# Attention of a graph network on one Trainium2 core: two chunks share a PSUM bank and one load, and the unpaired ones go to the end

## The chip, the cores and the metric

The kernel runs on one core of one Trainium2 chip. The time is that of the device for one execution of the whole program, in microseconds (us); several executions are timed and their median is taken. One further execution is profiled, and that one gives the trace.

## The reference

Two layers over a graph of 3125 nodes with 256 features and 50000 edges, sorted by `dst` in the input. The first layer is attention with 16 heads; the second sums neighbours' rows and ends in a GRU cell. Both end in a layer norm. The part that the change touches is the weighted sum of the first layer, `s` being the edge's source node and `t` its destination:

```
attn = _segment_softmax(compat, s, n)          # exp(compat - max of the segment) / (sum of the segment)
msg = (v[t] * attn[..., None]).reshape(e, DIM) # e = 50000, DIM = 256, 16 heads of 16
out = jax.ops.segment_sum(msg, s, num_segments=n)
```

## The kernel before

The nodes are cut into `NT` = 25 tiles of 128. The edges lie sorted by source in a DRAM table `rows` (512 floats each, the first 256 of them the value `v`). The edges of one tile are read in chunks of 128 rows; a tile has as many chunks as it needs, its last one running over into the next tile's edges. There are `J` = 416 chunks in all; `s.start_of[0]` holds each chunk's first row, `s.tile_of[0]` and `s.base[0]` its tile, and `s.relS` for each of its 128 edges the place of the source node in the tile (outside 0 to 127, where the edge belongs to another tile). The stages run one after the other with a barrier between them: constants, keys, count, starts, schedule, exchange (sorts the edges and writes `rows`), scores, softmax, attend, norm, neighbours, gru.

The change is in `stage_attend`, with a preparation in `slots()` of `stage_exchange`. For each chunk attend does this:

- **SyncE** (SP) loads 128 rows of 256 floats into `val`, one DMA for each chunk, the first row out of a register. `val` is a ring of four groups of `G` = 8 chunks; a group is loaded when the group four before has been weighted (`weighted`). Its loop has 32 chunks (`FOUR`) and begins with a load of 32 registers.
- **GpSimd** (POOL) multiplies the rows by the exponentials `s.score`, two chunks to an instruction (`msg`, a ring of two groups). It may be 16 chunks ahead of TensorE.
- **ScalarE** copies the exponentials beside each message (the softmax's denominator) and makes the one-hot matrices of the odd chunks, each by a Square and a Relu.
- **VectorE** (DVE) makes the one-hot matrices of the even chunks (`onehot`), one group ahead, and adds each finished chunk from PSUM to `s.acc`, at the tile's place, which it has in a register. Its loop has 16 chunks (`TWO`) and begins with a load of 16 registers.
- **TensorE** (PE) multiplies one-hot by message, 128 x 128 by 128 x 272 in float32, each chunk into a PSUM bank of its own (`ps[q]`, eight of them). One such product stands in the trace as two matmuls and two weight loads.

In what follows a pair is an even chunk and the odd one after it, and a turn is the end of one pass of an engine's loop and the start of the next.

## Time and profile before

| | us |
|---|---|
| median of 3 runs | 2083.64 (2082.47 to 2088.14) |
| the profiled execution's own time | 2089.05 |
| its span, first to last instruction | 2087.3 |
| attend: first load, first product, last addition (start) | 1079.2, 1092.5, 1347.0 |
| VectorE busy over the span | 1408.7 (67%) |
| TensorE busy over the span | 1448.9 (69%) |
| GpSimd busy over the span | 1072.5 (51%) |

Busy time is that of the engine's compute instructions. Instructions that only handle registers, wait, branch or issue a DMA aren't counted as busy: an engine that does nothing else shows 0. PE, PEld, DVE, ACT, POOL and SP are TensorE's matmuls, its weight loads, VectorE, ScalarE, GpSimd and SyncE; a q behind a name is the engine's instruction queue.

### The profile page before, as it was taken

Reading aid. Unit: us, or ns where it says so; the run is one execution under the profiler, and the core shown is the slowest. Engines: PE = TensorE matmul, PEld = TensorE weight load, DVE = VectorE, ACT = ScalarE, POOL = GpSimd, SP = SyncE. Lnnn points to the kernel's source line nnn. Section 1 sums busy time; section 2 is a strip of 40 time slices with the busy share of each in tenths; the row PEclk is TensorE's granted clock in tenths of the full one; section 3 lists DMA queues with packets and bytes.
Section 4 is the critical chain, followed back from the end, with each engine's and each line's share of the span. In section 5 each row is a group of like instructions: output and inputs, shape, how many; then the busy total and the mean of one; then the engine's idle time right before and its main releaser. Section 6 shows DMA issues by size and latency. Waiting matters only on the chain. (4 is left out here: it accounts for less than half of the span.)

```text
span 2087.3 us, 37718 instructions
## 1 busy us (share of the span) xinstructions
PE 1448.9 (69%) x6734; PEld 830.2 (40%) x6746; DVE 1408.7 (67%) x4166; ACT 640.5 (31%) x1402; POOL 1072.5 (51%) x1066
## 2 busy tenths in 40 slices
PE   1882556666666736888439888607888887888896
PEld 0331334333333425666326555403434433343453
DVE  4886545454545326999988989977556666565487
ACT  1761445444454421220126555400000000000243
POOL 3002577777777760000018888607777777777000
PEclk9995788888888875665559999957878889887898
DMA  5522788888888538999126776523333333334101
GB/s 118 143 80 67 248 313 283 300 292 297 293 292 291 219 112 299 331 313 323 47 70 209 212 221 212 165 86 114 104 105 105 104 106 104 105 105 96 24 26 37
DMA packets 248939, 363.83 MB, mean 174 GB/s; under 512 B 62423, under 2 KB 192240, under 8 KB 248804
## 3 DMA queue, kind: packets, MB, share of 16 engines
q0 software_dynamic: 53248, 156.99, 22.1%
q1 hardware_dynamic: 145330, 128.38, 20.2%
q10 hardware_dynamic: 50226, 76.90, 12.5%
q8 instruction: 55, 0.90, 0.2%
q14 instruction: 80, 0.66, 0.1%
HBM read 243.85 MB, written 124.89 MB: 177 GB/s over the span
## 5 line engine op out<-in xcount | busy, mean ns | idle before, releaser
L1190 POOL DMA_INDIRECT rows<-exchange_row,exchange_idx x416 | 426.0, 1024 | 162.9 <-issue 119.2
L1882 POOL DMA_INDIRECT neighbours_nbr<-h_rows,src_of x416 | 395.1, 950 | 179.1 <-issue 69.2
L1692 POOL TENSOR_TENSOR attend_msg<-attend_val,scores_or_h 128x512 f32<-128x512 f32 x208 | 213.6, 1060 | 348.6 <-DMA attend_val<-rows 336.8
L1919 PE MATMUL neighbours_nb_ps<-neighbours_nbr,neighbours_oh 128*128 128x272 f32 x832 | 303.5, 481 | 93.1 <-DMA neighbours_nbr<-h_rows,src_of 42.7
L1099 ACT ACTIVATE exchange_row<-exchange_psV 128x512 f32<-128x512 f32 x416 | 223.5, 604 | 304.0 <-DMA rows<-exchange_row,exchange_idx 160.4
L1175 PE MATMUL exchange_psV<-tab,exchange_hot 128*128 x1248 | 310.1, 371 | 0.0
L1971 DVE TENSOR_TENSOR acc<-acc,neighbours_nb_ps 128x272 f32 x416 | 179.1, 431 | 174.7 <-PE neighbours_nb_ps L1919 173.8
L1738 PE MATMUL attend_att_ps<-attend_msg,attend_oh 128*128 128x272 f32 x832 | 222.4, 417 | 46.9 <-DVE acc L1771 28.8
L1919 PEld LDWEIGHTS neighbours_nb_ps<-neighbours_nbr,neighbours_oh 128*128 128x128 f32 x832 | 153.8, 213 | 224.9 <-DVE neighbours_nbr L1957 172.1
L1456 PE MATMUL scores_psQ<-tab,scores_hot 128*128 x1248 | 176.8, 278 | 65.5 <-DVE scores_hot L1466 36.6
L1172 PE MATMUL exchange_psV<-parts,exchange_A6T 111*128 111x256 bf16 x416 | 128.7, 309 | 95.5 <-ACT exchange_row L1099 93.7
L1738 PEld LDWEIGHTS attend_att_ps<-attend_msg,attend_oh 128*128 128x128 f32 x832 | 142.4, 190 | 126.8 <-DVE acc L1771 86.9
L1456 PEld LDWEIGHTS scores_psQ<-tab,scores_hot 128*128 128x128 bf16 x1248 | 129.2, 107 | 109.9 <-issue 76.3
L1175 PEld LDWEIGHTS exchange_psV<-tab,exchange_hot 128*128 x1248 | 135.1, 108 | 75.6 <-issue 26.9
L1771 DVE TENSOR_TENSOR acc<-acc,attend_att_ps 128x272 f32 x416 | 161.0, 426 | 0.9 <-PE attend_att_ps L1738 0.4
L1955 DVE TENSOR_SCALAR neighbours_oh<-iota,relD 128x128 f32<-128x128 f32 x424 | 129.1, 304 | 33.3 <-PE neighbours_nb_ps L1919 19.0
L1939 ACT ACTIVATE gh<-neighbours_nb_psG 128x512 f32 x26 | 15.5, 597 | 381.8 <-PE neighbours_nb_psG L1906 381.8
L1754 DVE TENSOR_SCALAR attend_oh<-iota,by_source 128x128 f32<-128x128 f32 x212 | 97.1, 459 | 25.6 <-PE attend_att_ps L1738 25.5
L1906 PE MATMUL neighbours_nb_psG<-neighbours_wh,neighbours_hT 128*128 128x512 f32 (+1 forms) x208 | 111.7, 671 | 0.0
L1219 DVE SCALAR_TENSOR_TENSOR by_source<-scores_or_h,src_f,before 128x128 f32<-128x128 int16 x400 | 111.3, 346 | 0.4 <-DMA scores_or_h<-keyT 0.4
L1957 DVE TENSOR_SCALAR neighbours_nbr<-iota,type_of 128x16 f32<-128x16 f32 x424 | 107.6, 254 | 0.0
L1226 DVE TENSOR_TENSOR exchange_V<-scores_or_h,exchange_V 128x400 bf16<-128x400 f32 x25 | 21.3, 853 | 119.6 <-ACT exchange_V L1078 119.6
(316 smaller groups left out, 1979.2 us busy)
## 6 DMA issues: line engine op xcount, KB each, us to landing
attend_val<-rows SPq DMA_DIRECT2D x416, 128.0 KB
scores_kq<-rows ACTq DMA_DIRECT2D x208, 128.0 KB, 4.6
scores_kq<-rows SPq DMA_DIRECT2D x208, 128.0 KB, 3.6
scores_hot<-slotT SPq DMA_DIRECT2D x26, 512.0 KB
scores_or_h<-loT ACTq DMA_DIRECT2D x22, 512.0 KB
scores_or_h<-keyT ACTq DMA_DIRECT2D x22, 512.0 KB, 6.2
exchange_hot<-loD ACTq DMA_DIRECT2D x22, 512.0 KB, 5.9
exchange_rec_in<-planes SPq DMA_DIRECT2D x416, 2.0 KB
```

Of the source, the lines that this page charges most:

```text
L1099: act.activation(row[:, j % RING, :], psV[j % 4][:, :], ACT.Copy).then_inc(evicted, 1)
L1172: pe.matmul(ps[:, DIM:ROW], A6T[:, bass.ds(c, P)], s.parts[0:A6, 0:2 * DH], start=True, stop=False, skip_group_check=True)
L1175: last = pe.matmul(ps[:, 0:DIM + DH], chunk, s.tab[:, bass.ds(t, 1), a, 0:DIM + DH], start=False, stop=(a == 2), skip_group_check=True)
L1190: pool.indirect_dma_start(out=s.rows, out_offset=bass.IndirectOffsetOnAxis(ap=idx[:, j // G % 4, j % G:j % G + 1], axis=0), in_=row[:, j % ...
L1456: last = pe.matmul(psQ[r % BANKS][:, j % QUAD, :], hot[:, b % 3, j % SPAN * P:(j % SPAN + 1) * P], s.tab[:, bass.ds(t, 1), a, DIM + DH:], ...
L1692: pool.tensor_tensor(msg[:, half, q:q + 2, 0:DIM].rearrange("p g (h d) -> p g h d", h=H), val[:, group, q:q + 2, :].rearrange("p g (h d) - ...
L1738: pe.matmul(ps[q][:, 0:UW], oh[:, half, q, :], msg[:, half, q, :], start=True, stop=True).then_inc(summed, 1)
L1771: dve.tensor_tensor(acc[:, bass.ds(t, 1), :], acc[:, bass.ds(t, 1), :], ps[q][:, None, 0:UW], ALU.add).then_inc(added, 1)
L1882: pool.indirect_dma_start(out=nbr[j % TWO][:, 0:DIM], out_offset=None, in_=s.h_dram, in_offset=bass.IndirectOffsetOnAxis(ap=s.src_of[:, j: ...
L1919: pe.matmul(ps[q % 4][:, 0:LW], oh[:, half, q, :], nbr[half * G + q][:, :], start=True, stop=True).then_inc(summed, 1)
L1955: dve.tensor_scalar(oh[:, slot, q, :], s.iota[:, :], s.relD[:, bass.ds(n + q, 1)], None, ALU.is_equal).then_inc(oh_made, 1)
L1971: dve.tensor_tensor(s.acc2[:, bass.ds(t, 1), :], s.acc2[:, bass.ds(t, 1), :], ps[q % 4][:, None, 0:LW], ALU.add).then_inc(added, 1)
```

## The change

Chunks 2m and 2m+1, where they belong to the same tile, start 128 rows apart. So:

- SyncE loads both with one DMA of 256 rows (an odd chunk's own first row is no longer used). `rows` gets 128 more rows at its end, which one more DMA fills in the constants stage.
- TensorE adds the two products in one PSUM bank (`start` on the even, `stop` on the odd one), and VectorE adds the bank to `s.acc` once for both.
- An odd chunk whose tile isn't that of the even one before it (`twin` is 0) gets an all-zero one-hot in the main loop, by its entry in `minus`. It is done by itself behind the loop: a list `s.lone` of one entry for each tile but the first (24 in all; a tile whose first chunk has an even number gets an entry that adds nothing) is made in `slots()` by ten small instructions of VectorE. The 24 chunks are then worked one by one, each engine with its registers loaded in groups of eight, and SyncE loading one register more for each.
- VectorE's one-hots read `s.iota_b` (0 to 127 in two bytes) in the place of `s.iota` (four bytes). Their output stays float32.

```
             @block.sync, main loop
-                        for q in range(G):
+                        for q in range(0, G, 2):
                             at = sp.snap(first[group * G + q], min_val=0, max_val=E)
-                            sp.dma_start(val[:, group, q, :], s.rows[bass.ds(at, P), 0:DIM]).then_inc(val_in[group], 16)
+                            sp.dma_start(val[:, group, q:q + 2, :], s.rows[bass.ds(at, 2 * P), 0:DIM]
+                                         .rearrange("(k p) f -> p k f", p=P)).then_inc(val_in[group], 16)
             behind it
+                for group in range(LONE // G):
+                    sp.load(chunk, s.lone[0][0:1, 1 + group * G:1 + (group + 1) * G])
+                    sp.wait_ge(weighted, J + group * G + G)
+                    for q in range(G):
+                        c = sp.snap(chunk[q], min_val=0, max_val=J - 1)
+                        sp.load(first[q:q + 1], s.start_of[0][0:1, bass.ds(c, 1)])
+                        at = sp.snap(first[q], min_val=0, max_val=E)
+                        sp.dma_start(val[:, group, q, :], s.rows[bass.ds(at, P), 0:DIM]).then_inc(val_in[group], 16)
             @block.tensor
-                            pe.wait_ge(added, g + q + 1)
-                            pe.matmul(ps[q][:, 0:UW], oh[:, half, q, :], msg[:, half, q, :], start=True,
-                                      stop=True).then_inc(summed, 1)
+                            pe.matmul(ps[half * 4 + q // 2][:, 0:UW], oh[:, half, q, :], msg[:, half, q, :], start=(q % 2 == 0),
+                                      stop=(q % 2 == 1)).then_inc(summed, 1)
             @block.vector
-                dve.tensor_scalar(minus, s.relS[:, 0:J], -1.0, None, ALU.mult).then_inc(negated, 1)
+                dve.tensor_tensor(twin[:, :], tiles[:, :, 0], tiles[:, :, 1], ALU.is_equal).then_inc(zeroed, 1)
+                dve.scalar_tensor_tensor(out=twin[:, :], in0=by_two(s.relS[:, 0:J])[:, :, 1], scalar=1.0, in1=twin[:, :],
+                                         op0=ALU.add, op1=ALU.mult).then_inc(zeroed, 1)
+                dve.tensor_scalar(by_two(minus)[:, :, 1], twin[:, :], -1.0, 1.0, ALU.mult, ALU.add).then_inc(negated, 1)
                 def onehot(n, slot, q):
-                    dve.tensor_scalar(oh[:, slot, q, :], s.iota[:, :], s.relS[:, bass.ds(n + q, 1)], None,
+                    dve.tensor_scalar(oh[:, slot, q, :], s.iota_b[:, :], s.relS[:, bass.ds(n + q, 1)], None,
                                       ALU.is_equal).then_inc(even_made, 1)
-                        for q in range(G):
-                            if q % 2 == 0:
-                                onehot(g + G, 1 - half, q)
+                        for q in range(0, G, 2):
+                            onehot(g + G, 1 - half, q)
-                            dve.wait_ge(summed, g + q + 1 + TWO)
+                            dve.wait_ge(summed, g + q + 2 + TWO)
             behind it
+                for group in range(LONE // G + 1):
+                    if group < LONE // G:
+                        dve.load(slot, s.lone[1][0:1, 1 + group * G:1 + (group + 1) * G])
+                    for q in range(G):
+                        if group < LONE // G:
+                            c = dve.snap(slot[q], min_val=0, max_val=J)
+                            dve.wait_ge(summed, J + group * G + q + 1)
+                            dve.tensor_scalar(oh[:, group % 2, q, :], s.iota_b[:, :], s.relS[:, bass.ds(c, 1)], None,
+                                              ALU.is_equal).then_inc(lone_made, 1)
+                        if group:
+                            k = (group - 1) * G + q
+                            dve.wait_ge(summed, J + k + 1 + TWO)
+                            acc = s.acc[k % 2]
+                            dve.tensor_tensor(acc[:, k + 1, :], acc[:, k + 1, :], ps[k % G][:, 0:UW], ALU.add).then_inc(added, 1)
```

The order of the instructions at three places. On VectorE, inside the loop of attend, this is one pair before (`L1754` the one-hot, `L1771` an addition; ISA and REGISTER_ALU handle registers):

```order
L1753 REGISTER_ALU
L1754 ISA
L1754 TENSOR_SCALAR attend_oh<-iota,by_source 128x128
L1766 ISA
L1771 ISA
L1771 TENSOR_TENSOR acc<-acc,attend_att_ps 128x272
L1766 ISA
L1769 REGISTER_ALU
L1771 ISA
L1771 TENSOR_TENSOR acc<-acc,attend_att_ps 128x272
```

And this is the same pair of the change (`L1814` the one-hot, `L1831` the addition):

```order
L1813 REGISTER_ALU
L1814 ISA
L1814 TENSOR_SCALAR attend_oh<-iota_b,by_source 128x128
L1826 ISA
L1829 REGISTER_ALU
L1831 ISA
L1831 TENSOR_TENSOR acc<-acc,attend_att_ps 128x272
```

One addition of the two is gone, and the one-hot reads the two-byte copy; nothing else moved.

On SyncE, behind the loop of attend, the change has this for the first lone chunks (`lone` is the list, `start_of` the chunks' first rows):

```order
L1702 TENSOR_LOAD lone
L1705 ISA
L1706 TENSOR_LOAD start_of
L1707 ISA
L1708 DMA attend_val<-rows 128x256
L1705 ISA
L1706 TENSOR_LOAD start_of
L1707 ISA
L1708 DMA attend_val<-rows 128x256
```

Each of the 24 lone loads stands behind a register load of its own; before, the loop's last DMA was SyncE's last work of the stage.

On VectorE, behind the loop of attend, the second group of lone chunks begins so, the first having had eight one-hots alone:

```order
L1837 TENSOR_LOAD lone
L1842 ISA
L1842 TENSOR_SCALAR attend_oh<-iota_b,by_source 128x128
L1849 TENSOR_TENSOR acc<-acc,attend_att_ps 128x272
L1842 ISA
```

In all there are 24 such one-hots and 24 such additions, which come after the main loop's last addition.

## Rows read from the trace of the kernel before

**Rows 1.** The page: span, busy time of each engine.

```profile
span 2087.3 us, 37718 instructions
PE 1448.9 (69%) x6734; PEld 830.2 (40%) x6746; DVE 1408.7 (67%) x4166; ACT 640.5 (31%) x1402; POOL 1072.5 (51%) x1066
```

**Rows 2.** Attend by windows: busy us (instructions) of each engine, granted clock, DMA share, GB/s.

```profile
1150.00:1200.00 50.00, 43.62 (x165) 27.46 (x163) 44.84 (x124) 29.72 (x94) 43.17 (x43) 1.00 0.70 212
1200.00:1250.00 50.00, 44.12 (x166) 27.90 (x166) 44.80 (x125) 29.57 (x93) 41.39 (x41) 1.00 0.72 220
```

**Rows 3.** SyncE's loads by line, then by time: start, us, count in two passes.

```profile
L1681 SPq DMA_DIRECT2D attend_val<-rows x416: 332/333/883, 1079.2 to 1331.1; - x139
...
1119.45 19.85 SPq L1681 DMA_DIRECT2D attend_val<-rows  x33
...
1138.96 19.84 SPq L1681 DMA_DIRECT2D attend_val<-rows  x33
...
1197.49 8.39 SPq L1681 DMA_DIRECT2D attend_val<-rows  x16
```

**Rows 4.** Who waited for whom, 1094 to 1340 (GpSimd) and 1100 to 1340 (others).

```profile
POOL attend_msg L1692 <- DMA attend_val<-rows: 27.0, 24, 2.4
POOL attend_msg L1692 <- PE attend_att_ps L1738: 11.0, 14, 2.4
...
PEld attend_att_ps L1738 <- DVE acc L1771: 85.6, 173, 2.0
...
DVE attend_oh L1754 <- PE attend_att_ps L1738: 24.5, 24, 1.1
```

**Rows 5.** GpSimd's multiplications by line (min/median/max ns, starts), then a run of eight.

```profile
L1692 POOL TENSOR_TENSOR attend_msg<-attend_val,scores_or_h x208: 1053/1060/1068, 1085.7 to 1337.2; 128x512 f32<-128x512 f32 x104
...
1098.15 6.14 POOL L1692 TENSOR_TENSOR attend_msg<-attend_val,scores_or_h 128x512 f32<-128x512 f32 x6 [0.39 <-PE attend_att_ps L1738]
...
1184.47 8.18 POOL L1692 TENSOR_TENSOR attend_msg<-attend_val,scores_or_h 128x512 f32<-128x512 f32 x8 [2.42 <-PE attend_att_ps L1738]
```

**Rows 6.** VectorE's one-hots and additions by line: min/median/max ns, starts.

```profile
L1754 DVE TENSOR_SCALAR attend_oh<-iota,by_source x212: 274/400/1145, 1091.8 to 1346.5; 128x128 f32<-128x128 f32 x106
...
L1771 DVE TENSOR_TENSOR acc<-acc,attend_att_ps x416: 421/425/440, 1094.6 to 1347.0; 128x272 f32 x139
```

**Rows 7.** VectorE in order of time: beside a busy GpSimd, over a turn, beside an idle one.

```profile
1199.26 0.40 DVE L1754 TENSOR_SCALAR attend_oh<-iota,by_source 128x128 f32<-128x128 f32 x1
1199.58 0.77 DVE L1771 TENSOR_TENSOR acc<-acc,attend_att_ps 128x272 f32 x2
1200.27 0.40 DVE L1754 TENSOR_SCALAR attend_oh<-iota,by_source 128x128 f32<-128x128 f32 x1
1200.59 0.77 DVE L1771 TENSOR_TENSOR acc<-acc,attend_att_ps 128x272 f32 x2
1202.40 0.29 DVE L1754 TENSOR_SCALAR attend_oh<-iota,by_source 128x128 f32<-128x128 f32 x1 [1.03 <-PE attend_att_ps L1738]
...
1343.78 0.28 DVE L1754 TENSOR_SCALAR attend_oh<-iota,by_source 128x128 f32<-128x128 f32 x1
1343.97 0.78 DVE L1771 TENSOR_TENSOR acc<-acc,attend_att_ps 128x272 f32 x2
1344.67 0.28 DVE L1754 TENSOR_SCALAR attend_oh<-iota,by_source 128x128 f32<-128x128 f32 x1
```

**Rows 8.** A turn that ended badly, in order of time, and TensorE's pace.

```profile
1328.81 0.76 PEld L1738 LDWEIGHTS attend_att_ps<-attend_msg,attend_oh 128*128 128x128 f32 x4 [0.26 <-DVE acc L1771]
1330.03 2.08 POOL L1692 TENSOR_TENSOR attend_msg<-attend_val,scores_or_h 128x512 f32<-128x512 f32 x2 [0.69 <-PE attend_att_ps L1738]
...
1330.12 1.05 DVE L1754 TENSOR_SCALAR attend_oh<-iota,by_source 128x128 f32<-128x128 f32 x1 [1.02 <-PE attend_att_ps L1738]
...
1331.57 0.19 PEld L1738 LDWEIGHTS attend_att_ps<-attend_msg,attend_oh 128*128 128x128 f32 x1 [2.01 <-DVE acc L1771]
...
1340.89 3.93 PE L1738 MATMUL attend_att_ps<-attend_msg,attend_oh 128*128 128x272 f32 x16 [0.93 <-DVE acc L1771]
```

**Rows 9.** Register loads by line: sixteen, eight and one register.

```profile
L1760 DVEq TENSOR_LOAD <-tile_of x26: 1096/1101/1150, 1092.0 to 1338.8; - x26
...
L1388 SPq TENSOR_LOAD <-start_of x26: 520/528/715, 787.6 to 986.2; - x26
...
L2219 SPq TENSOR_LOAD <-unsorted x1: 475/475/475, 15.6 to 15.6; - x1
```

**Rows 10.** VectorE, other lines: instructions that mix two-byte and four-byte elements.

```profile
L660 DVE TENSOR_SCALAR skip<-schedule_left,pcol x1: 435/435/435, 177.9 to 177.9; 128x416 f32<-128x416 f32 x1
...
L664 DVE TENSOR_SCALAR okS<-schedule_left,pcol x1: 436/436/436, 179.1 to 179.1; 128x416 bf16<-128x416 f32 x1
...
L1303 DVE TENSOR_SCALAR scores_or_h<-scores_or_h x25: 424/434/684, 711.0 to 742.0; 128x416 bf16<-128x416 f32 x25
```

**Rows 11.** In order of time: the start of attend, and DMAs of 128 and 3072 rows.

```profile
11.48 0.53 SPq L142 DMA_DIRECT2D rows<-constants_pad  x1
...
1085.99 5.72 DVE L1749 MEMSET acc<- 128x6800 f32 x1 [1.36 <-issue]
1091.75 2.97 DVE L1754 TENSOR_SCALAR attend_oh<-iota,by_source 128x128 f32<-128x128 f32 x5
...
1348.64 0.40 SPq L1795 DMA_DIRECT2D norm_x_rows<-in_x  x1
```

**Rows 12.** VectorE in the exchange stage, in order of time: one of `slots()`, the first of scores.

```profile
707.75 0.19 DVE L1286 TENSOR_TENSOR scores_or_h<-scores_or_h 128x25 f32<-128x25 f32 x1
...
787.23 0.06 DVE L1493 MEMSET pen<- 128x1 bf16 x1 [30.68 <-PEq L81]
```

More of the change, by code:

```diff
@@ L142, in _ @@
                 sp.dma_start(s.rows[E:EPAD, :], pad[:, :]).then_inc(pads, 16)
+                sp.dma_start(s.rows[EPAD:EPAD + P, :], pad[:, :]).then_inc(pads, 16)
                 sp.dma_start(s.planes[None, :, E:EPAD], pad_planes[:, :, :]).then_inc(pads, 16)
-                sp.wait_ge(pads, 32)
+                sp.wait_ge(pads, 48)
             @block.gpsimd
@@ L962, in stage_exchange @@
         few = lambda a, dt=F32: words[:, 3 * J + a * NT:3 * J + (a + 1) * NT].bitcast(dt)
+        own = words[0:1, 3 * J + 8 * NT + 2 * P:3 * J + 13 * NT + 2 * P].rearrange("p (a t) -> p a t", a=5)
+        odd, odd_i = own[:, 0:3, :], own[:, 3:5, :].bitcast(I32)
         slotT = words[0:QJ, 3 * J + 8 * NT:3 * J + 8 * NT + 2 * P].bitcast(BF16)
@@ L1656, in stage_attend @@
 def stage_attend(nc, s):
+    LONE = NT - 1
     with ExitStack() as ctx:
@@ L1664, in stage_attend @@
         off = sb("off", [P, 2, P], F32)
+        twin = sb("twin", [P, J // 2], F32)
+        lone_made = sem("lone_made")
         minus = s.validS
@@ L1688, in _ @@
                         g, half = i + group * G, group % 2
-                        pool.wait_ge(val_in[group], i * 4 + 16 * G)
+                        pool.wait_ge(val_in[group], i * 2 + 8 * G)
                         for q in range(0, G, 2):
@@ L1695, in _ @@
                                                ALU.mult).then_inc(weighted, 2)
+                chunk = [pool.alloc_register(f"att_lone{q}") for q in range(G)]
+                for group in range(LONE // G):
+                    pool.load(chunk, s.lone[0][0:1, 1 + group * G:1 + (group + 1) * G])
+                    pool.wait_ge(val_in[group], J * 2 + 16 * G)
+                    for q in range(G):
+                        c = pool.snap(chunk[q], min_val=0, max_val=J - 1)
+                        pool.wait_ge(summed, J + group * G + q + 1)
+                        pool.tensor_tensor(msg[:, group % 2, q, 0:DIM].rearrange("p (h d) -> p h d", h=H),
+                                           val[:, group, q, :].rearrange("p (h d) -> p h d", h=H),
+                                           s.score[:, bass.ds(c, 1), :].rearrange("p g h -> p (g h)")[:, :, None]
+                                           .to_broadcast([P, H, DIM // H]), ALU.mult).then_inc(weighted, 1)
             @block.scalar
@@ L1721, in _ @@
                                            scale=-1.0).then_inc(odd_made, 1)
+                chunk = [act.alloc_register(f"att_lone{q}") for q in range(G)]
+                for group in range(LONE // G):
+                    act.load(chunk, s.lone[0][0:1, 1 + group * G:1 + (group + 1) * G])
+                    act.wait_ge(summed, J + group * G + G)
+                    for q in range(G):
+                        c = act.snap(chunk[q], min_val=0, max_val=J - 1)
+                        act.activation(msg[:, group % 2, q, DIM:UW], s.score[:, bass.ds(c, 1), :].rearrange("p g h -> p (g h)"),
+                                       ACT.Copy).then_inc(copied, 1)
             @block.tensor
@@ L1728, in _ @@
                     for group in range(4):
-                        g, half, g_half = i + group * G, group % 2, n * TWO + group * (G // 2)
+                        g, half, pair = i + group * G, group % 2, n * TWO + group * (G // 2)
                         pe.wait_ge(copied, g + G)
@@ L1732, in _ @@
                             if q % 2 == 0:
-                                pe.wait_ge(even_made, g_half + q // 2 + 1)
+                                pe.wait_ge(even_made, pair + q // 2 + 1)
+                                pe.wait_ge(added, pair + q // 2 + 1)
                             else:
-                                pe.wait_ge(odd_made, g_half + q // 2 + 3)
+                                pe.wait_ge(odd_made, pair + q // 2 + 3)
                             pe.wait_ge(weighted, g + q // 2 * 2 + 2 + FOUR)
-                            pe.wait_ge(added, g + q + 1)
-                            pe.matmul(ps[q][:, 0:UW], oh[:, half, q, :], msg[:, half, q, :], start=True,
-                                      stop=True).then_inc(summed, 1)
+                            pe.matmul(ps[half * 4 + q // 2][:, 0:UW], oh[:, half, q, :], msg[:, half, q, :], start=(q % 2 == 0),
+                                      stop=(q % 2 == 1)).then_inc(summed, 1)
+                for k in range(LONE):
+                    pe.wait_ge(copied, J + k + 1)
+                    pe.wait_ge(lone_made, k + 1)
+                    pe.wait_ge(weighted, J + k + 1 + FOUR)
+                    pe.wait_ge(added, J // 2 + k + 1)
+                    pe.matmul(ps[k % G][:, 0:UW], oh[:, k // G % 2, k % G, :], msg[:, k // G % 2, k % G, :], start=True,
+                              stop=True).then_inc(summed, 1)
             @block.vector
@@ L1758, in _ @@
                     onehot(0, 0, q)
-                with chunks(dve, J, TWO) as i:
+                with dve.Fori(0, J // TWO) as n:
+                    i, pair = dve.snap(n * TWO), dve.snap(n * G)
                     dve.load(tile, s.tile_of[0][0:1, bass.ds(i, TWO)])
@@ L2158, in build @@
     dram = lambda n, sh, dt: nc.dram_tensor(n, sh, dt, kind="Internal").ap()
-    s.rows = dram("rows", (EPAD, ROW), F32)
+    s.rows = dram("rows", (EPAD + P, ROW), F32)
     s.planes = dram("planes", (4, EPAD), F32)
@@ L2181, in build @@
         s.src_of = sb("src_of", [P, J + TWO], I32)
+        s.lone = [sb(f"lone{k}", [1, NT], I32) for k in range(2)]
         s.type_of = sb("type_of", [P, J + G], F32)
```

27 lines of the change are left out of this document (23 added, 4 removed).

## The prediction, made before the change was run

> **What bounds attend now.** The whole change, but for small pieces, is in one stage of some 268 of the 2087.3 us [rows 1]. I read its windows first: no engine is full. VectorE is busy 44.8 of 50 us, TensorE 44, GpSimd 41 to 43, and the DMA engines at 0.70 to 0.72 [rows 2]. The waits then name a chain: TensorE waited 85.6 us for VectorE, GpSimd 27.0 us for the loads and 11.0 us for TensorE [rows 4]. The one engine that no busy column shows is SyncE, whose DMA issues don't count. By time it shows: a pass of 32 loads takes 1138.96 - 1119.45 = 19.51 us, and in mid-pass 16 loads follow each other in 8.39 us, 0.524 each, without a gap in which SyncE could have waited [rows 3]. 32 x 0.524 is 16.8; the other 2.7 us are the turn with its load of 32 registers. So **SyncE's issuing sets the pace: 13 passes x 19.51 = 253.6 us**, and the first and last load are indeed 251.9 us apart [rows 3]. For 16 chunks that is 9.76 us.
>
> What stands right behind it:
> - **GpSimd.** 208 multiplications; in a run of eight they start (8.18 - 1.06) / 7 = 1.017 us apart [rows 5]: 8.14 us for 16 chunks.
> - **VectorE.** Beside an idle GpSimd a one-hot takes 0.28 and a pair (one-hot, two additions) 0.89. Beside a busy one the one-hot takes 0.40 and the pair 1.01 to 1.02, which is GpSimd's step, not VectorE's own [rows 7]. The maximum is 1145 ns, a whole multiplication, while GpSimd's 208 stay within 1053 to 1068 [rows 6, 5]. Right before the loop five one-hots in a row took 2.97 us [rows 11]. I read this as: VectorE's one-hot is let in only where one of GpSimd's instructions ends, **one one-hot to a multiplication**, and it is always VectorE that waits. Each turn costs VectorE another 1.1 us (2.13 between one-hots for 1.02), the load of 16 registers [rows 7, 9]. Beside a GpSimd that never stops, 16 chunks take VectorE nine steps of 1.017, 9.15 us.
> - **TensorE.** 16 matmuls (4 pairs) in 3.93 us [rows 8], under 1 us a pair: 7.9 us.
>
> **The change, part by part.**
>
> *One load for two chunks.* A DMA of 3072 rows held SyncE for 0.40 us, one of 128 rows for 0.53 [rows 11]: the issue doesn't grow with the rows. A pass becomes 16 x 0.524 + 2.7 = 11.1 us where it was 19.51. SyncE is out. The transfers: 212 GB/s at a share of 0.70 [rows 2] make some 300 at full share; GpSimd's step asks for 256 KB in 1.017 us, 258 GB/s, a share of 0.86. It holds, and the ring is three groups (12 us) deep, against 4 x 0.524 for the issue and 2.3 for landing (first load 1079.2, eight issues of 0.524, first multiplication 1085.7 [rows 3, 5]). Cost on the path: nothing.
>
> *One addition less for a pair.* A pair of additions takes 0.77 [rows 7], so a pair of chunks needs VectorE 0.89 - 0.39 = 0.50 to 0.67 us of its own instead of 0.89. But if the one-hot waits for GpSimd's next ending, the time saved becomes waiting: beside a busy GpSimd the pair still takes 1.017. This is the step on which the answer hangs.
>
> On this the Trainium skill ("SBUF — State Buffer", Who interferes with whom) says that a VectorE instruction in a two-port mode and a GpSimd instruction exclude each other for the whole instruction, and that whoever starts first wins. By it GpSimd should at times wait up to 0.28 us for a one-hot; the trace shows GpSimd never longer than 1068 ns, so the sum leaves that out. By the page alone 212 waits of 0.28 would be 59 us.
>
> *The two-byte copy.* Four-byte to two-byte output took 436 ns where four-byte to four-byte took 435, and the mixed kind `L1303` shows both 424 and 684 ns, so mixing doesn't rid an instruction of the wait for GpSimd [rows 10]. I put this edit at 0; its other bound is rival B. The skill ("Vector Engine (DVE) Microarchitecture Reference", 5.1 Performance modes) makes the two-port mode for one source depend on where the operands lie and not on their type, which gives the same 0.
>
> *The main loop.* GpSimd is free to run at 8.14 us for 16 chunks, VectorE follows at 9.15. At the start VectorE is four pairs behind GpSimd; TensorE and GpSimd tolerate about seven (eight slots, less the 1.3 us from a one-hot's end to the multiplication that its pair's product frees: 1328.81 to 1330.03, 1.22, plus the start [rows 8]). So three turns are paid by the lead; then GpSimd has to stand. Worked through from such a stand (a one-hot ends at 0): GpSimd starts at 1.3, and until then VectorE makes two more one-hots unhindered, at 0.67 and 1.34; then one per step, 2.5, 3.5, 4.5, 5.5, 6.5; the turn puts the ninth at 8.6. GpSimd stands 0.4 us for it. The next turn finds no such gain, and the 17th one-hot ends at 18.2, GpSimd again standing, 1.5 us. Two loops of VectorE take 18.2 us where GpSimd alone takes 16.3: **0.95 us lost per turn**. Of 26 passes 22 turns pay it: 20.9 us.
> GpSimd's last end: the eleventh multiplication starts at 1098.15 [rows 5], plus 0.75 for the two more instructions in the preparation of `minus` (each about 0.4, as `L660` [rows 10]), plus 197 x 1.017 + 1.06 = 201.4, gives 1300.3; plus 20.9: **1321.2**, before 1337.2 + 1.06 = 1338.3.
>
> *The drain.* VectorE and TensorE are then some seven pairs behind, at just under 1 us each: 7 us (before, from 1338.3 to 1347.4: 9.1 us).
>
> *The lone chunks.* All of VectorE's part comes behind its main loop: 24 one-hots at 0.28 to 0.32 and 24 additions at 0.39: 7.7 + 9.3 = 17.0; three loads of eight registers, 0.6 each (SyncE's take 0.53 [rows 9]): 1.8. Together **18.8 us**, 21 to 22 if the one-hots wait for GpSimd here too. SyncE's lone loads cost about 1.0 us each (register load 0.475, issue 0.53 [rows 9, 11]), 25 us with the group loads, but they may begin 24 chunks (12 us) before GpSimd's end; the last lands some 16 us behind it, TensorE and VectorE are through 22 us behind it: less than the 7 + 18.8 of VectorE, so hidden.
>
> *The rest.* The pad's DMA: +0.5 us [rows 11], with the other engines standing. Ten instructions in `slots()`, about 0.2 each: 2 us at 706, in a stage at whose end VectorE stands for 30.7 us [rows 12]: 0, at most 2.
>
> Sum: attend ends at 1321.2 + 7 + 18.8 = 1347.0 and ended at 1347.4; with the pad 0.1 us. On the profiled execution that is 2089.1 again; it was 5.4 us above the median of the runs, and as a difference it goes onto the median: 2083.64 + 0, about **2083.5**.
>
> **The rivals**, as differences. A measurement of this kernel tells 0.3%, 6.3 us, from nothing.
> - **A, what the sum says: no change (0.43).** The issue bound goes, the one-hot's wait for GpSimd takes its place at some 9.1 us for 16 chunks, and the lone chunks give back the 17 us that the loop gained. Range -6 to +6.
> - **B, the loop goes at GpSimd's pace (0.31).** Either the two-byte source takes the one-hot off GpSimd's port, or VectorE's shorter pair lets it catch up in small gaps. Without any standing GpSimd ends at 1300.3, the stage 22 us later (SyncE's lone loads then count): 1322.3, -24.6 us, 2059. With 0.4 us lost per turn: 1300.3 + 8.8 + 7 + 18.8 = 1334.9, -12 us, 2071.5. Against it: the rows of mixed types and the five one-hots in 2.97 us.
> - **C, the waits fall in step (0.26): slower.** In [rows 8] GpSimd started 0.09 us before VectorE's one-hot, which then took 1.05, and TensorE stood 2.01 us. With GpSimd always released by the pair that VectorE has just made possible, two successive steps add up to 1.3 + 1.14 = 2.44, 1.22 a pair, and 16 chunks take 10.0 us. It decides from 9.4 us for 16 chunks on (22 x 0.29 = 6.3). If all loops do so: 22 x 0.9 = +20, 2103; half of them +10, 2094; the lone chunks at 22 us add 3. For it: all three engines are tight once the lead is spent. Against it: each standing of GpSimd lets VectorE catch up.
>
> **The numbers.** The likeliest is A, 2083.5; its own range 2077 to 2090. For 8 in 10 I take 2065 to 2096, which leaves out the outer half of B and the worst of C. Faster 0.31, same 0.43, slower 0.26.
>
> **What would show it.** SyncE's loads: 208, with waits between groups. GpSimd's wait for loads gone, its wait for TensorE some 20 us or more where it was 11. One-hots with a median of about 0.6 to 0.8 us (they wait longer, coming earlier), a pair still every 1.02 us. The last multiplication of the main loop at about 1321, the last addition at 1347, with some 19 us of lone work after the main one. I am wrong in A's step if the one-hot's median is near 0.3 beside a busy GpSimd (then B), or if GpSimd's starts alternate between 1.0 and 1.4 (then C); wrong in the tail if loop end to stage end is far from 26 us.

## The result, and the profile after

The changed kernel takes 2065.01 us (median of 4 runs, 2063.61 to 2069.35); the kernel before took 2084.02 (median of 4, 2082.47 to 2088.14). The ratio is 0.9907, 95% interval 0.9887 to 0.9927: 19.0 us faster, which is the loop at GpSimd's pace (rival B), not the "no change" that I forecast. It lies outside the 2077 to 2090 of my sum, and just inside the lower end of my 8 in 10 (2065), which I had put there for half of B. The profiled execution is one of 2064.68 us.

The page of the changed kernel, and attend by the same two windows as in [rows 2]:

```profile
span 2062.9 us, 36712 instructions
...
PE 1460.1 (71%) x6794; PEld 843.4 (41%) x6794; DVE 1403.6 (68%) x4018; ACT 644.7 (31%) x1426; POOL 1081.0 (52%) x1090
```

```profile
1150.00:1200.00 50.00, 50.00 (x198) 33.33 (x198) 50.00 (x100) 34.77 (x110) 50.00 (x50) 1.00 0.80 257
1200.00:1250.00 50.00, 50.00 (x198) 33.40 (x199) 50.00 (x100) 35.52 (x112) 50.00 (x50) 1.00 0.82 257
```

GpSimd, VectorE and TensorE now all show 50.00 of 50 us. A column that is full doesn't say that its engine is the bound. The instructions by line tell them apart (min/median/max ns of one, first and last start), beside [rows 3], [rows 5, 6] and [rows 9]:

```profile
L1698 SPq DMA_DIRECT2D attend_val<-rows x208: 372/373/1250, 1075.7 to 1281.8; - x104
...
L1708 SPq DMA_DIRECT2D attend_val<-rows x24: 332/333/350, 1284.6 to 1309.4; - x24
...
L1719 POOL TENSOR_TENSOR attend_msg<-attend_val,scores_or_h x208: 1051/1070/1077, 1082.1 to 1295.1; 128x512 f32<-128x512 f32 x104
L1730 POOL TENSOR_TENSOR attend_msg<-attend_val,scores_or_h x24: 616/620/636, 1296.1 to 1315.9; 128x256 f32<-128x256 f32 x24
...
L1814 DVE TENSOR_SCALAR attend_oh<-iota_b,by_source x212: 273/748/1093, 1088.9 to 1301.2; 128x128 f32<-128x128 bf16 x106
L1842 DVE TENSOR_SCALAR attend_oh<-iota_b,by_source x24: 274/296/694, 1303.8 to 1317.4; 128x128 f32<-128x128 bf16 x24
...
L1831 DVE TENSOR_TENSOR acc<-acc,attend_att_ps x208: 422/425/439, 1091.9 to 1301.5; 128x272 f32 x104
L1849 DVE TENSOR_TENSOR acc<-acc,attend_att_ps x24: 423/429/434, 1307.7 to 1320.4; 128x272 f32<-128x272 f32 x24
...
L1821 DVEq TENSOR_LOAD <-tile_of x26: 1096/1102/1145, 1089.1 to 1295.2; - x26
```

GpSimd's 208 multiplications run from 1082.1 to 1295.1: 213.0 us for 207 steps, 1.029 on average, 1.017 but for the beginning (251.5 us in [rows 5]). That is its own pace, and the waits behind the beginning (who waited for whom, 1094 to 1330; us, times, longest) say so:

```profile
PEld attend_att_ps L1784 <- POOL attend_msg L1719: 48.7, 187, 0.4
...
POOL attend_msg L1730 <- DMA attend_val<-rows: 6.4, 2, 4.8
...
POOL attend_msg L1719 <- PE attend_att_ps L1784: 1.0, 2, 0.8
```

In the loop GpSimd waits 1.0 us for TensorE and nothing for loads ([rows 4]: 11.0 and 27.0), and TensorE waits for GpSimd where it waited for VectorE. From the first load to the end of the last addition attend takes 245.2 us (1075.7 to 1320.9) after 268.2 (1079.2 to 1347.4): 23.0 less. With the pad's 0.5 back that leaves 22.5, against 19.0 by the medians and 15 to 24 by the interval of the ratio. The starts of attend lay between 1073.5 and 1079.2 in all the executions below, so stages are compared from their own start.

### The profile page after: what moved, and what is told of

It reads as the page before. It is cut to its first block and busy times, and to the rows that moved or that the text cites. A ratio compares the mean times of both kernels' runs of the same rounds, so it can differ in the third digit from the quotient of the medians.

```text
span 2062.9 us, 36712 instructions
## 1 busy us (share of the span) xinstructions
PE 1460.1 (71%) x6794; PEld 843.4 (41%) x6794; DVE 1403.6 (68%) x4018; ACT 644.7 (31%) x1426; POOL 1081.0 (52%) x1090
## 5 line engine op out<-in xcount | busy, mean ns | idle before, releaser
L1996 PE MATMUL neighbours_nb_ps<-neighbours_nbr,neighbours_oh 128*128 128x272 f32 x832 | 297.5, 475 | 86.8 <-DMA neighbours_nbr<-h_rows,src_of 36.7
L1784 PE MATMUL attend_att_ps<-attend_msg,attend_oh 128*128 128x272 f32 x832 | 211.8, 415 | 17.4 <-DVE attend_oh L1814 17.4
L1814 DVE TENSOR_SCALAR attend_oh<-iota_b,by_source 128x128 f32<-128x128 bf16 x212 | 153.1, 724 | 1.1 <-PE attend_att_ps L1784 0.9
L1983 PE MATMUL neighbours_nb_psG<-neighbours_wh,neighbours_hT 128*128 128x512 f32 (+1 forms) x208 | 123.0, 730 | 0.0
L1175 PEld LDWEIGHTS exchange_psV<-parts,exchange_A6T 111*128 x416 | 44.4, 107 | 139.7 <-issue 124.6
```

The costliest lines, as they stand in the source:

```text
L1175: pe.matmul(ps[:, DIM:ROW], A6T[:, bass.ds(c, P)], s.parts[0:A6, 0:2 * DH], start=True, stop=False, skip_group_check=True)
L1784: pe.matmul(ps[half * 4 + q // 2][:, 0:UW], oh[:, half, q, :], msg[:, half, q, :], start=(q % 2 == 0), stop=(q % 2 == 1)).then_inc(summed, 1)
L1814: dve.tensor_scalar(oh[:, slot, q, :], s.iota_b[:, :], s.relS[:, bass.ds(n + q, 1)], None, ALU.is_equal).then_inc(even_made, 1)
L1996: pe.matmul(ps[q % 4][:, 0:LW], oh[:, half, q, :], nbr[half * G + q][:, :], start=True, stop=True).then_inc(summed, 1)
```

## The experiments

Each kernel's ratio is to the kernel before, run beside it. "Multiplications" is from the first start to the last of GpSimd's 208 in the loop, "attend" from the first load to the end of the last addition, both from the profiled execution. e7_before_256 and e9_no_lone have no lone chunks: e9_no_lone leaves their messages out, and e7_before_256 gives the odd chunk of a pair of two tiles the rows behind the even one's, so their times count and their sums don't.

| kernel | median us | ratio, 95% interval | multiplications us | attend us |
|---|---|---|---|---|
| before | 2084.02 | | 251.5 | 268.2 |
| changed | 2065.01 | 0.9907 (0.9887 to 0.9927) | 213.0 | 245.2 |
| e1_iota_f32 | 2066.54 | 0.9924 (0.9897 to 0.9951) | 211.8 | 245.1 |
| e2_load_twice | 2066.19 | 0.9916 (0.9889 to 0.9944) | 213.1 | 245.1 |
| e3_load_four | 2065.56 | 0.9917 (0.9890 to 0.9944) | 213.3 | 245.8 |
| e4_iota_psum | 2062.25 | 0.9903 (0.9875 to 0.9930) | 213.0 | 242.4 |
| e5_load_half | 2063.43 | 0.9916 (0.9889 to 0.9942) | 214.6 | 246.2 |
| e6_load_quarter | 2100.82 | 1.0091 (1.0071 to 1.0110) | 243.8 | 281.6 |
| e7_before_256 | 2067.60 | 0.9932 (0.9916 to 0.9949) | 233.9 | 251.2 |
| e8_after_128 | 2108.78 | 1.0130 (1.0113 to 1.0147) | 251.6 | 288.5 |
| e9_no_lone | 2043.84 | 0.9811 (0.9790 to 0.9833) | 213.5 | 226.2 |
| e10_lone_start | 2067.66 | 0.9921 (0.9902 to 0.9941) | 213.6 | 245.0 |
| e11_tail_split | 2063.32 | 0.9900 (0.9880 to 0.9920) | 213.4 | 242.8 |
| e12_tail_psum | 2058.76 | 0.9878 (0.9857 to 0.9899) | 212.8 | 239.8 |

**The two halves of the main change apart.** First the loads alone in the kernel before:

```diff
-                        for q in range(G):
+                        for q in range(0, G, 2):
                             at = sp.snap(first[group * G + q], min_val=0, max_val=E)
-                            sp.dma_start(val[:, group, q, :], s.rows[bass.ds(at, P), 0:DIM]).then_inc(val_in[group], 16)
+                            sp.dma_start(val[:, group, q:q + 2, :], s.rows[bass.ds(at, 2 * P), 0:DIM]
+                                         .rearrange("(k p) f -> p k f", p=P)).then_inc(val_in[group], 16)
```

> The kernel before with the loads of 256 rows alone (banks, additions and one-hots as before; the odd chunk of a pair whose chunks are of different tiles gets the rows that follow the even one's, so those messages are wrong). Theory (GpSimd, VectorE and SyncE each have a limit close by): SyncE's 9.76 us for 16 chunks are gone, and VectorE holds it next, since its one-hot and two additions are 0.27 + 0.85 = 1.12 us beside a pair of GpSimd's 1.017, and its queue needs 8.3: 9.0 to 9.7 us for 16 chunks, 2063 to 2081 us. Rival (the loads alone were the bound, VectorE is never late): GpSimd's 8.13 for 16, and without lone chunks 2041 us.

Then the changed kernel with two loads of 128 rows for a pair:

```diff
-                            sp.dma_start(val[:, group, q:q + 2, :], s.rows[bass.ds(at, 2 * P), 0:DIM]
-                                         .rearrange("(k p) f -> p k f", p=P)).then_inc(val_in[group], 16)
+                            sp.dma_start(val[:, group, q, :], s.rows[bass.ds(at, P), 0:DIM]).then_inc(val_in[group], 16)
+                            at = sp.snap(first[group * G + q + 1], min_val=0, max_val=E)
+                            sp.dma_start(val[:, group, q + 1, :], s.rows[bass.ds(at, P), 0:DIM]).then_inc(val_in[group], 16)
```

> The changed kernel with two loads of 128 rows for each pair instead of one of 256. Theory (SyncE's issuing was the bound of before and would be it again): 9.76 us for 16 chunks instead of 8.13, 26 by 1.63 = 42 us more, 2107 us, and the lone chunks still behind it. Rival (the banks and the single addition are what made it faster): 2065 us.

Measured: 2067.60 and 2108.78 us, both within what the theory gave. By the column of multiplications: the loads alone save 17.6 us of 251.5, the shared bank alone nothing, both together 38.5. So SyncE's issuing was the bound of before, and behind it lay a second one that only the shared bank lifts. The multiplications of e8_after_128 are:

```profile
L1720 POOL TENSOR_TENSOR attend_msg<-attend_val,scores_or_h x208: 1048/1057/1136, 1082.0 to 1333.6; 128x512 f32<-128x512 f32 x104
```

Of its 43.8 us over the changed kernel 38.6 stand in this loop; behind it GpSimd waits 13.3 us for lone rows, where it waited 6.4, and the last addition comes 4.9 us later. In e7_before_256 the second bound is VectorE. That shows in its first window (columns as in [rows 2]), in the waits (1094 to 1290) and in VectorE's instructions in order of time at a turn (start, us, idle before):

```profile
1150.00:1200.00 50.00, 44.48 (x175) 29.25 (x173) 44.03 (x132) 31.96 (x102) 45.46 (x45) 1.00 0.72 229
```

```profile
PEld attend_att_ps L1740 <- DVE acc L1773: 57.2, 133, 1.4
DVE attend_oh L1756 <- PE attend_att_ps L1740: 21.0, 21, 1.1
...
POOL attend_msg L1694 <- PE attend_att_ps L1740: 17.0, 19, 0.9
```

```profile
1197.11 0.47 DVE L1756 TENSOR_SCALAR attend_oh<-iota,by_source 128x128 f32<-128x128 f32 x1
1197.51 0.77 DVE L1773 TENSOR_TENSOR acc<-acc,attend_att_ps 128x272 f32 x2
1199.23 0.39 DVE L1756 TENSOR_SCALAR attend_oh<-iota,by_source 128x128 f32<-128x128 f32 x1 [0.95 <-PE attend_att_ps L1740]
```

Not one step of 1.017 but 2.12 lie between these one-hots, and GpSimd stands 17.0 us for TensorE. From one turn to the next it is 9.09 us for 16 chunks. That is my forecast's 9.1 and its 0.95 us lost per turn; 22 turns pay it, as forecast, and the multiplications take 20.9 us more than the changed kernel's. **The sum was right for this kernel, the loads without the shared bank.** Only the walk's uneven stands (0.4 and 1.5 us by turns) didn't occur: GpSimd stands some 0.9 at each.

**Is it the two-byte source?** The changed kernel with the four-byte 0 to 127:

```diff
-                    dve.tensor_scalar(oh[:, slot, q, :], s.iota_b[:, :], s.relS[:, bass.ds(n + q, 1)], None,
+                    dve.tensor_scalar(oh[:, slot, q, :], s.iota[:, :], s.relS[:, bass.ds(n + q, 1)], None,
```

> The change with one part undone: VectorE's one-hots read the four-byte 0 to 127 again. Theory (GpSimd's multiplications, one per 1.017 us, set the loop, and the two-byte source frees nothing, since the one-hot's median is 748 ns in the changed kernel): as the changed kernel, 2065 us within 4, one-hot median within 30 ns of 748. Rival (the two-byte source gives VectorE the time that my prediction missed at its turns): the turn costs 0.95 us again, 22 to 26 turns, 2086 to 2090 us.

Measured: 2066.54 us, and the one-hots' mean is the changed kernel's: 727 ns here, 724 there (busy us, mean ns, idle).

```profile
L1814 DVE TENSOR_SCALAR attend_oh<-iota,by_source 128x128 f32<-128x128 f32 x212 | 153.8, 727 | 1.1 <-PE attend_att_ps L1784 0.9
```

```profile
L1814 DVE TENSOR_SCALAR attend_oh<-iota_b,by_source 128x128 f32<-128x128 bf16 x212 | 153.1, 724 | 1.1 <-PE attend_att_ps L1784 0.9
```

That edit is worth nothing that can be measured, and the one-hot still waits for GpSimd. I call this waiting the lock.

**What became of the turn.** Two kernels wrote the load of 16 registers two and four times, one behind the other:

```diff
                     dve.load(tile, s.tile_of[0][0:1, bass.ds(i, TWO)])
+                    dve.load(tile, s.tile_of[0][0:1, bass.ds(i, TWO)])
```

> The change, with VectorE's load of 16 registers at each of its 26 turns issued twice (1.1 us more for its queue per turn). Theory (the queue runs ahead of the engine: it needs about 5.9 of the 8.13 us of 16 chunks, so 2.2 us are free, and the load lies beside a one-hot that waits for the port): no change, 2065 us within 4. Rival, as my prediction had it (a load is paid where it stands): 26 turns by 1.1 us, 2093 us.

> The same load issued four times (3.3 us more per turn). Theory of the queue that runs ahead: 5.9 + 3.3 = 9.2 us against 8.13, so about 1.1 us a turn come through, 26 turns, some 28 us: 2085 to 2100 us, and the one-hot behind the load begins late. Rival 1 (the load takes nothing from VectorE's queue at all, however many there are): 2065. Rival 2 (each is paid in full): 26 by 3.3 = 86 us, 2150 us.

They took 2066.19 and 2065.56 us and say nothing of the load: the trace of either has 26 of them, as before the edit, so the built program holds one load where the source has two or four. They only repeat the changed kernel, within 1.2 us. So the load was put where its registers are used: in e5_load_half at the head of each half, in e6_load_quarter ahead of each second pair, whose diff is this:

```diff
-                    dve.load(tile, s.tile_of[0][0:1, bass.ds(i, TWO)])
                     for half in range(2):
                         g = i + half * G
                         for q in range(0, G, 2):
+                            if q % 4 == 0:
+                                dve.load(tile, s.tile_of[0][0:1, bass.ds(i, TWO)])
                             onehot(g + G, 1 - half, q)
```

> The last two runs on the load showed nothing, since the built program holds one load where several stood one behind the other. Here each half of VectorE's pass loads the 16 registers anew, and both loads stay: 2 in 16 chunks instead of 1. Theory (the queue needs about 5.9 of the 8.13 us of 16 chunks and runs ahead): 5.9 + 1.1 = 7.0, no change, 2065 us within 4. Rival, as my prediction had it: 26 by 0.95 to 1.1 = 25 to 29 us, 2090 to 2094 us.

> The same with a load ahead of every second pair, 4 in 16 chunks. Theory: 5.9 + 3 by 1.1 = 9.2 us against 8.13, 1.07 us come through in each of 26 turns, 28 us: 2085 to 2100 us. Rival 1 (paid in full): 26 by 3.3 = 86, 2150 us. Rival 2 (the loads take nothing from the queue): 2065 us.

Measured: 2063.43 us with 52 loads, 2100.82 with 104 (rows of VectorE's queue, of the one kernel and of the other):

```profile
L1823 DVEq TENSOR_LOAD <-tile_of x52: 1096/1101/1141, 1087.5 to 1298.1; - x52
```

```profile
L1825 DVEq TENSOR_LOAD <-tile_of x104: 1096/1100/1158, 1088.8 to 1334.5; - x104
```

The first 26 more loads, 28.6 us of them, cost 1.6 us of multiplications (213.0 to 214.6), all in the first two passes; from the third on a pass of 16 chunks takes 8.13 us as before. The next 52, 57 us, cost 29.2 us (214.6 to 243.8): from the fourth pass on each takes some 9.44, 1.3 more. "Paid where it stands" fails both (2090 to 2094 us, and 2150), and "the queue takes no part" (2065) fails the second: VectorE's queue has a budget in 16 chunks, 3 x 1.1 - 1.3 = 2.0 us beyond its one load, and what exceeds it is paid. GpSimd in order of time over one pass of e6_load_quarter, then the waits (1094 to 1330), show that it stands twice in a pass:

```profile
1199.11 2.07 POOL L1719 TENSOR_TENSOR attend_msg<-attend_val,scores_or_h 128x512 f32<-128x512 f32 x2 [0.62 <-PE attend_att_ps L1784]
1201.74 6.20 POOL L1719 TENSOR_TENSOR attend_msg<-attend_val,scores_or_h 128x512 f32<-128x512 f32 x6 [0.56 <-PE attend_att_ps L1784]
1208.56 2.07 POOL L1719 TENSOR_TENSOR attend_msg<-attend_val,scores_or_h 128x512 f32<-128x512 f32 x2 [0.62 <-PE attend_att_ps L1784]
```

```profile
DVE attend_oh L1814 <- PE attend_att_ps L1784: 46.7, 74, 1.4
POOL attend_msg L1719 <- PE attend_att_ps L1784: 28.6, 48, 0.8
```

The changed kernel's turn in order of time, first VectorE's instructions, then the load in its queue (min/median/max ns, first and last start):

```profile
1197.56 0.42 DVE L1831 TENSOR_TENSOR acc<-acc,attend_att_ps 128x272 f32 x1
1197.90 0.75 DVE L1814 TENSOR_SCALAR attend_oh<-iota_b,by_source 128x128 f32<-128x128 bf16 x1
1198.57 0.42 DVE L1831 TENSOR_TENSOR acc<-acc,attend_att_ps 128x272 f32 x1
1198.93 0.73 DVE L1814 TENSOR_SCALAR attend_oh<-iota_b,by_source 128x128 f32<-128x128 bf16 x1
```

```profile
L1821 DVEq TENSOR_LOAD <-tile_of x1: 1103/1103/1103, 1197.6 to 1197.6; - x1
```

The load runs from 1197.6 to 1198.7. Meanwhile the engine still has an addition, a one-hot of 0.75 us (two thirds of it a wait for GpSimd) and another addition from its queue; the next one-hot, at 1198.93, is 0.01 to 0.02 us late. In e7_before_256 the load began at 1197.9 with 0.38 us of additions left: its last addition ends at 1198.28, the load at 1199.0, the one-hot comes at 1199.23. Same load, same lock, but a pair there has one instruction more on the engine and its queue, and the queue has no lead.

The queue's own work can be read behind a load, where it runs free. The register instruction ahead of each one-hot comes three times in 1.13 us in the changed kernel and in 1.69 us in e7_before_256 (rows of its line, the changed kernel's from 1198 to 1200.2, the other's from 1198 to 1201):

```profile
L1813 DVEq ALU_OP  x3: 40/40/40, 1198.7 to 1199.8; - x3
```

```profile
L1755 DVEq ALU_OP  x3: 40/40/40, 1199.0 to 1200.7; - x3
```

That is 0.57 and 0.84 us for a pair. With 0.47 for the loop's branch (1197.13 to 1197.60) and 1.14 for each load and the gap behind it, my estimate of the queue's work for 16 chunks is 6.2 us in the changed kernel, 7.3 in e5_load_half, 9.6 in e6_load_quarter and 8.4 in e7_before_256. Against GpSimd's 8.13 the first two are free and the last two aren't, as measured; e6_load_quarter's 9.44 is about its queue's sum.

One more thing differs between e7_before_256 and the changed kernel: a PSUM bank comes round again after 8 chunks there and after 16 here. No run changes that alone. The next kernel has a round of 8 again and keeps 8.13 us, but it changes the one-hot's source too; and in the changed kernel's rows the one-hot behind the turn isn't late, so no depth is used up there.

**The one-hot without the lock.** The last candidate: does it matter to the loop that VectorE is locked to GpSimd? A copy of 0 to 127 in a PSUM bank of its own, the pairs' sums in four banks (TensorE waits for the addition four pairs back):

```diff
+                dve.tensor_copy(ps[7][:, 0:P], s.iota_b[:, :]).then_inc(zeroed, 1)
...
-                    dve.tensor_scalar(oh[:, slot, q, :], s.iota_b[:, :], s.relS[:, bass.ds(n + q, 1)], None,
+                    dve.tensor_scalar(oh[:, slot, q, :], ps[7][:, 0:P], s.relS[:, bass.ds(n + q, 1)], None,
...
-                            pe.matmul(ps[half * 4 + q // 2][:, 0:UW], oh[:, half, q, :], msg[:, half, q, :], start=(q % 2 == 0),
+                            pe.matmul(ps[q // 2][:, 0:UW], oh[:, half, q, :], msg[:, half, q, :], start=(q % 2 == 0),
```

> The change, with the 0 to 127 of VectorE's one-hots read from a PSUM bank of their own, and the sums of pairs in four banks instead of eight. Theory: the one-hot no longer waits for the port that GpSimd holds (274 to 300 ns instead of 748), VectorE is busy for about 0.7 of each 1.017 us, and the time stays within 4 us of 2065, since GpSimd's pace sets the loop. Rival (VectorE's lock to GpSimd slows GpSimd or the loop itself): GpSimd's steps fall below 1.015 us and the kernel gains, 1 us for each 5 ns of step.

Measured: 2062.25 us. Its first window, then VectorE at a turn:

```profile
1150.00:1200.00 50.00, 50.00 (x198) 33.20 (x196) 33.59 (x99) 35.12 (x111) 50.00 (x51) 1.00 0.82 255
```

```profile
1199.39 0.44 DVE L1832 TENSOR_TENSOR acc<-acc,attend_att_ps 128x272 f32 x1 [0.32 <-PE attend_att_ps L1784]
1201.23 0.35 DVE L1815 TENSOR_SCALAR attend_oh<-attend_att_ps,by_source 128x128 f32<-128x128 f32 x1 [1.40 <-PE attend_att_ps L1784]
1201.56 0.44 DVE L1832 TENSOR_TENSOR acc<-acc,attend_att_ps 128x272 f32 x1
1201.92 0.35 DVE L1815 TENSOR_SCALAR attend_oh<-attend_att_ps,by_source 128x128 f32<-128x128 f32 x1
1202.18 0.43 DVE L1832 TENSOR_TENSOR acc<-acc,attend_att_ps 128x272 f32 x1
1202.53 0.34 DVE L1815 TENSOR_SCALAR attend_oh<-attend_att_ps,by_source 128x128 f32<-128x128 f32 x1
```

VectorE falls from 50.00 to 33.59 of 50 us: a third of its full column was the lock. Its turn is now plainly to be seen, 1.40 us of standing, since its queue no longer has work of the engine to hide behind. Then it catches up at 0.61 to 0.69 us a pair, and GpSimd's 50.00 is untouched. Attend is some 2.8 us shorter, 2.4 of it behind the last multiplication and none of it in the loop. So there are two ways in which a turn costs nothing: the queue has its lead, or the engine catches up, which it can't where each of its one-hots waits for the end of a multiplication.

**The tail.** The changed kernel without its lone chunks:

```diff
-    LONE = NT - 1
+    LONE = 0
```

> The changed kernel without its lone chunks at the end (their messages are missing from the sums). Theory (the loop ends at GpSimd's pace and the tail is paid in full behind it): main additions end at 1301.9 and the lone ones at 1320.9, so 19 us less, 2046 us; together with the shared bank's gain the pairing would then be worth that much more. Rival (the tail lies beside what follows it, since only VectorE and the norm's first additions wait for it): less than 10 us, above 2055.

Measured: 2043.84 us, attend 226.2 instead of 245.2: the tail costs 19.0 us. The multiplications take what they took (213.5), so all of it lies behind the loop; VectorE's last addition is the loop's:

```profile
L1831 DVE TENSOR_TENSOR acc<-acc,attend_att_ps x208: 422/424/440, 1092.1 to 1301.2; 128x272 f32 x104
```

I then tried to shorten it. First the lone chunks' first rows ready for SyncE in `s.lone[2]` (made in the preparation from `s.start`):

```diff
-                    sp.load(chunk, s.lone[0][0:1, 1 + group * G:1 + (group + 1) * G])
+                    sp.load(chunk, s.lone[2][0:1, 1 + group * G:1 + (group + 1) * G])
...
-                        c = sp.snap(chunk[q], min_val=0, max_val=J - 1)
-                        sp.load(first[q:q + 1], s.start_of[0][0:1, bass.ds(c, 1)])
-                        at = sp.snap(first[q], min_val=0, max_val=E)
+                        at = sp.snap(chunk[q], min_val=0, max_val=E)
```

> The changed kernel, with the first row of each lone chunk written out in the preparation (one more VectorE instruction), so that SyncE loads 8 of them at once instead of one by one behind another load: some 0.4 us for a lone load instead of 1.08. Theory (GpSimd's 6.4 us of waits for lone rows go, after which VectorE's 0.55 us of one-hot and addition for each lone chunk binds): 3 to 5 us less than 2065. Rival (VectorE is the bound of the tail already): within 1 us of 2065.

Measured: 2067.66 us; attend 245.0. GpSimd's last lone product comes 15.6 us behind its last pair (1298.4 to 1314.0) instead of 20.8, and the last addition where it came before:

```profile
L1729 POOL TENSOR_TENSOR attend_msg<-attend_val,scores_or_h x24: 617/622/707, 1299.4 to 1314.0; 128x256 f32<-128x256 f32 x24
...
L1848 DVE TENSOR_TENSOR acc<-acc,attend_att_ps x24: 423/430/433, 1310.9 to 1323.5; 128x272 f32<-128x272 f32 x24
```

The theory fell and the rival held: GpSimd's 6.4 us of waiting lay beside VectorE's tail, which takes 18.7 us after 18.9. Then half of the lone one-hots on ScalarE:

```diff
-                        if group < LONE // G:
+                        if group < LONE // G and q % 2 == 0:
                             c = dve.snap(slot[q], min_val=0, max_val=J)
...
+                        if q % 2:
+                            if q + 2 < G:
+                                away(k + 2)
+                            act.wait_ge(off_made, J // 2 + k // 2 + 2)
+                            act.activation(oh[:, group % 2, q, :], off[:, k // 2 % 2, :], ACT.Relu, bias=s.ones[:, 0:1],
+                                           scale=-1.0).then_inc(lone_odd, 1)
```

> The same, with the one-hots of every second lone chunk made by ScalarE, as in the loop. Theory: VectorE needs 0.42 + 0.27 / 2 = 0.56 by busy time instead of 0.69 for a lone chunk, so GpSimd's 0.58 binds: 5 to 7 us less than 2065, and 2 less than with VectorE alone. Rival (the tail hangs on VectorE's late start, 7.7 us behind GpSimd's first lone product): no more than the 3 to 5 of the run before.

and with it the one-hots from PSUM, by the edit of e4_iota_psum:

> The tail's two edits together with the one-hots from PSUM, which let VectorE finish the loop 4 us earlier (1297.0 instead of 1301.5). Theory (the gains are of one chain and add): 8 to 10 us less than 2065, 2055 to 2057 us. Rival (GpSimd's last product comes when it came, so only what lies behind it counts): as the run before.

Measured: 2063.32 and 2058.76 us, attend 242.8 and 239.8. The split, which has e10_lone_start's edit in it, gives 2.4 us, less than half of the 5 to 7 that I expected: VectorE starts its lone part at 1305.2, 7.7 us behind GpSimd's, and a lone group waits for products of the group before. The two together give 5.4 us of attend and 6.3 by the medians, where I expected 8 to 10. With the one-hots from PSUM, VectorE's last pair comes 2.8 us behind GpSimd's last (1295.9 to 1298.7) instead of 6.4 (1295.1 to 1301.5):

```profile
L1718 POOL TENSOR_TENSOR attend_msg<-attend_val,scores_or_h x208: 1052/1205/1352, 1083.1 to 1295.9; 128x512 f32<-128x512 f32 x104
...
L1834 DVE TENSOR_SCALAR attend_oh<-attend_att_ps,by_source x212: 340/345/352, 1090.2 to 1298.0; 128x128 f32<-128x128 f32 x106
L1851 DVE TENSOR_TENSOR acc<-acc,attend_att_ps x208: 424/437/440, 1093.2 to 1298.7; 128x272 f32 x104
...
L1869 DVE TENSOR_TENSOR acc<-acc,attend_att_ps x24: 424/428/439, 1304.0 to 1316.1; 128x272 f32<-128x272 f32 x24
```

e12_tail_psum is the fastest kernel that leaves nothing out: 0.9878 of before, and its slowest run (2059.87) is below the changed kernel's fastest (2063.61). The intervals of the two ratios still touch (0.9857 to 0.9899 and 0.9887 to 0.9927).

## Why the prediction was wrong, step by step

- **SyncE's issuing as the bound of before**: right. 208 loads instead of 416, GpSimd's wait for loads in the loop from 27.0 us to none, and with 416 loads back (e8_after_128) the 251.6 us are back too. That an issue doesn't grow with the rows was not quite so: 373 ns with 256 rows, 333 with 128. It changed nothing.
- **The transfers hold**: right. 257 GB/s at a share of 0.80 to 0.82, where I had 258 at 0.86.
- **One one-hot to a multiplication**: right. The median of 748 ns is in the 0.6 to 0.8 that I named, GpSimd's multiplications stay within 1051 to 1077. By the Trainium skill ("SBUF — State Buffer", Who interferes with whom) the first to start holds the pair of ports and the other is blocked; this trace agrees for VectorE and still has no case of GpSimd blocked.
- **The two-byte copy at 0**: right (e1_iota_f32).
- **The step that failed**: "Each turn costs VectorE another 1.1 us", which became "0.95 us lost per turn" and 20.9 us. The changed kernel loses nothing there. I took the turn from [rows 7], from a kernel whose queue had no lead over its engine, and carried it to one whose pair has one instruction less. I wrote that "the time saved becomes waiting"; I missed that the load in the queue runs beside that waiting. The runs show it: with the extra addition the turn costs its 0.95 (e7_before_256), without it nothing, with twice the loads still nothing, with four times as many 1.3 a turn. The trace of before had a sign of it: the load of [rows 9] at 1092.0 lies in the middle of the five one-hots of [rows 11], which run from 1091.75 to 1094.72 without a gap. The Trainium skill ("Perfetto Trace Analysis", DVE / Act Engine Instruction) has the rule: an instruction goes into a wait queue, and the sequencer is free for the next one before it has run. I hadn't weighed it; the trace agrees, with a load that begins at 1197.60, beside an addition that began at 1197.56 and ahead of a one-hot and an addition still to run.
- **The walk through two loops** (18.2 us against 16.3) fell with that step for the changed kernel; what stands in front of it held. GpSimd's last start was to be 1299.2 without the loss and was 1295.1, in an execution whose attend began 3.5 us earlier: from the first start 213.5 expected, 213.0 measured.
- **The tail**: right in sum. From GpSimd's end in the loop to the last addition 24.7 us (25.8 expected), of which 18.9 are lone work (18.8), and e9_no_lone gives 19.0. That the parts meet so closely is luck: VectorE's loads of eight registers took 1.85 us each where I had 0.6, and it stood 3.0 us in the lone work (I had 1.8), but its instructions took 15.9 where I had 17.0. That SyncE's lone loads are hidden holds too (e10_lone_start).
- **The rest**: the pad's DMA 0.5, `slots()` nothing that shows.

Rival B had this end and about its size (-24.6 us; the profiled executions are 24.4 apart, the medians 19.0). Of its two causes the two-byte source is out. The shorter pair was indeed what did it, but not by catching up in gaps: the queue got ahead, and there was nothing to catch up. Rival C didn't occur: GpSimd's starts lie 1.014 to 1.022 apart through every turn behind the first two. Its sum was a little off, too: 1.22 a pair is 9.8 us for 16 chunks, where I had 10.0.

## What to carry to other kernels

In these kernels a register load in an engine's queue cost only where the queue had no lead over its engine. Before a turn's price is carried from one kernel to another, add up both, the queue's work and the engine's, for a whole pass: here the removed addition gave VectorE 0.39 us and its queue 0.27 for each pair, and the runs with more loads say that the queue's part decides. No run takes one from the engine and leaves the other. And a change that fixes the first bound is to be priced against the second alone: each half of this one, taken by itself, gave 17.6 us and nothing, and the two together 38.5, of which the tail took 19 back.

## What the runs showed of the hardware that I had not expected

- A load of 16 registers (1.10 us) in VectorE's queue ran wholly beside the engine's work; 52 of them in some 214 us were free but for the first passes, 104 cost 29 us.
- A one-hot of 128x128 whose source lies in PSUM takes 340 to 352 ns beside a GpSimd that never stops, one whose source lies in SBUF a median of 748, whether of two or of four bytes. GpSimd's starts are 1.016 us apart (median) beside either, though its own durations are shown longer in the first case (median 1205 in e12_tail_psum, 1070 in the changed kernel): the starts are to be read, not the durations.
